# Two of GpSimd's seven decayed chunks moved into the next iteration, and one convolution step of VectorE moved behind a copy, in a gated delta-rule layer

## The chip, the cores and the metric

One Trainium2 chip, one of its cores. The metric is the device time of one execution in microseconds (us), median of the runs shown. Six queues matter here: TensorE (PE in the profile, PEld for its weight loads), VectorE (DVE), ScalarE (ACT), GpSimd (POOL), and SyncE (SP), which issues the loads from device memory. Each engine works through its own list of instructions in order and waits on semaphores that the others raise.

## The reference, cut to what matters

Two layers over 1024 tokens of width 256, each an attention-like part multiplied by a gate made by a mixture of experts. The change lies in the second layer's attention, a gated delta rule with 16 key heads, each serving two value heads. The step below is what a token does to a head's state; the kernel works on chunks of 128 tokens.

```python
mixed = hidden_states @ W_qkv
z = (hidden_states @ W_z).reshape(B, T, NV, DV)
...
conv = sum((xp[:, i:i + T, :] * conv_w[:, i] for i in range(KC)))
mixed = _silu(conv)
...
def step(S, xs):
    qt, kt, vt, gt, bt = xs
    S = S * jnp.exp(gt)[..., None, None]
    kS = jnp.einsum('bhk,bhkv->bhv', kt, S)
    S = S + bt[..., None, None] * kt[..., :, None] * (vt - kS)[..., None, :]
    o = jnp.einsum('bhk,bhkv->bhv', qt, S)
    return (S, o)
...
o = o * jax.lax.rsqrt(var + 1e-06) * norm_w * _silu(z)
return o.reshape(B, T, value_dim) @ W_out
```

## The kernel before, in words

The first layer and the second layer's experts come first. Then `stage_l1` runs a loop of 16 iterations, one for each key head with its two value heads; all that the change touches is this loop and the few instructions ahead of it. Nothing is scheduled by a planner: the order on each engine is written out by hand, one block of code for each engine, and the blocks meet in semaphores.

An iteration `i` has these stretches, in the order of TensorE's block (lines 1476 to 1621):

- **The turn of the iteration.** TensorE makes the last decay factors, the products of keys with keys and queries (L1492), turns the previous head's gated outputs (`turn_outputs`, L1360, two calls of four transposes for each half of the chunks) and multiplies them by the output weights (`project_out`, L1371). The second half of the outputs waits for `s_og`, which VectorE raises in `gate_outputs` (L1996), which in turn waits for `s_rr`, raised by GpSimd in `rsqrt_outputs` (L1830 to L1834).
- **The inverse of a triangular matrix** begins: row products (L1515), a chain of small VectorE steps (L2145, L2148).
- **The next head's projections**, `project(i + 1, n)`, eight of them (L1324), on weights `w_conv_st` that SyncE loads in this same iteration (L1298). The first of them waits for that load (`s_wc`, L1320).
- **Doublings of the inverse**, in two full levels and a last one. In the last one VectorE copies X from PSUM (L2195), TensorE multiplies by it (L1577), then turns the next head's keys (`turn_kq`, L1346), which waits for two finished convolutions (`s_cvd`).
- **Eight chunks** in sequence (L1584 to L1621), where the state S goes from TensorE to ScalarE to TensorE to VectorE and back. The gate's projection `project_z` is laid between.

GpSimd's block (lines 1903 to 1953) has in each iteration: `eps_q` (L1907), the scaled natural keys `k_nat_decayed` (L1914, four instructions of 128x512), a small copy of convolution taps (L1919), one step of the inverse (L1923), and then, along the eight chunks, `decayed(c)` for chunks 1 to 7 of the *next* head: two instructions each (L1840) that multiply keys and queries, out of `conv`, by a row of decays, `decay_rows`, into `kq_decayed`. Chunk c of the next head may be written when TensorE has read chunk c of this one, so `decayed(c)` waits for `s_su` (for c = 7 for `s_aw`, raised by the last product of the chunk loop, L1620). Behind `decayed(c)` comes `gate_z(c - 1)` (L1932), the product of outputs with silu(z); after the last one `rsqrt_outputs(i, 1)` and the copy `totals`.

SyncE's block (lines 1294 to 1303) has in each iteration this order:

```python
sp.wait_ge(s_kqe, i * 7 + 7)
decay_rows(m.egc_rows[bass.ds(2 * i + 2, 2), :])
sp.wait_ge(s_pj, i * 8 + 8)
sp.dma_start(wc[:]...).then_inc(s_wc, 16)
sp.wait_ge(s_zp, i * NC + 1)
sp.dma_start(wz[:]...).then_inc(s_wz, 16)
sp.wait_ge(s_op, i * 4 + 4)
sp.dma_start(wo[:]...).then_inc(s_wo, 16)
decay_factors(...)
```

So the load of the decay rows (L1263, 1 MB) waits until all seven chunks of `kq_decayed` are made (`s_kqe` is raised once for each chunk), and the loads of `w_conv_st` (L1298), `w_z_st` (L1300), `w_out_st` (L1302) and the log-decay factors are issued behind it. TensorE (L1583) and VectorE (L2170) wait for the same count of `s_kqe`, both much later in the iteration.

VectorE's block (lines 2113 to 2225) has the convolutions of the next head laid between its other work, popped from the list `todo` by `more(n)`. `conv_op(r, t, k)` with k = 0 is L1966, with k = 1 to 3 it is L1968, with k = 4 it is the last step with the tanh, L1977. In the doublings the calls are: five steps first, two behind the first level, three behind the second, then the two copies of X, one more step, and `silu_z(i, 0)`. The three are steps (1, 2), (1, 3) and (2, 0); the one behind X is (1, 4), which `turn_kq` waits for.

Of the kernel before, what the change touches and what calls it, by code (L numbers as in the profile page):

```python
# [23 lines left out]
NC = T // P  # L24
# [1035 lines left out]
FIRST = 4  # L1060
# [15 lines left out]
def stage_l1(nc, m, router1, w_ba, dt_bias, a_log, norm_w, w_tap, gu1, down1, w_conv, w_z, w_out, out):  # L1076

    with ExitStack() as ctx:
# [3 lines left out]
        def sem(name):  # L1082
            return ctx.enter_context(nc.semaphore(name))
# [128 lines left out]
        s_su, s_S, s_aw, s_o = sem("S_update"), sem("S_made"), sem("O_made"), sem("O_copied")  # L1212
# [586 lines left out]
        def _(pool):  # L1799
            g = nc.gpsimd  # L1800

            def passed():

                pool.sem_inc(s_passed, 1)
# [22 lines left out]
            def rsqrt_outputs(i, half):  # L1827
                of = slice(4 * half, 4 * half + 4)
                n = i * 6 + 3 * half
                g.tensor_scalar(ro[:, of], var[:, of], 1.0 / DK, None, ALU.mult).then_inc(s_rr, 1)  # L1830
                pool.wait_ge(s_rr, n + 7)
                g.tensor_tensor(ro[:, of], ro[:, of], epsq[:, of].unsqueeze(2).broadcast_to([P, 4, 2]), ALU.add).then_inc(s_rr, 1)
                pool.wait_ge(s_rr, n + 8)
                g.tensor_tensor(ro[:, of], ro[:, of], m.minus_half[:, 0:1].unsqueeze(2).broadcast_to([P, 4, 2]), ALU.pow).then_inc(s_rr, 1)  # L1834

            def decayed(c):

                at = slice(c * P, (c + 1) * P)
                for e in range(2):
                    op = g.tensor_tensor(kqe[:, e, :, at], cv[:, 0:2, at], egr[:, e, at].unsqueeze(1).broadcast_to([P, 2, P]), ALU.mult)  # L1840
                op.then_inc(s_kqe, 1)

            def totals(r):
                heads = slice(0, 2) if isinstance(r, int) else bass.ds(2 * r, 2)
                g.tensor_copy(scal[:, NAMES["etot"]], m.eg[:, 2, heads, :]).then_inc(s_etot, 1)
# [51 lines left out]
            pool.wait_ge(s_gcst, 96)  # L1897
            pool.wait_ge(s_egr, 16)
            passed()
            for c in range(1, NC):  # L1900
                decayed(c)
            passed()
            with pool.Fori(0, NK) as i:

                pool.wait_ge(s_acc, i * 16 + 16)
                passed()
                g.tensor_scalar(epsq[:], ss[:, 1, :], 1e-6 * DK, 1e-12 * DK, ALU.mult, ALU.add).then_inc(s_hm, 1)  # L1907
                pool.wait_ge(s_o, i * NC + 1)
                pool.wait_ge(s_kn, i * 2 + 2)
                passed()  # L1910
                for e in range(2):
                    for half in range(2):
                        of = slice(4 * half, 4 * half + 4)
                        op = g.tensor_tensor(ke[:, e, of], knat[:, of], m.eg[:, 1, bass.ds(2 * i + e, 1), of].rearrange("p h c -> p (h c)")  # L1914
                                             .unsqueeze(2).broadcast_to([P, NC // 2, P]), ALU.mult)
                    op.then_inc(s_ke, 1)
                pool.wait_ge(s_conv, i * 4 + 4)
                passed()
                g.tensor_copy(tap[:], m.taps[:, bass.ds(i + 1, 1), :, :].rearrange("p a b c -> p (a b) c")).then_inc(s_taps, 1)  # L1919

                pool.wait_ge(s_ch, i * SUBS + SUBS)
                pool.wait_ge(s_u, i * 4 + 4)
                g.tensor_tensor(pd[:, 1].rearrange("p c (b i) -> p c b i", i=BLK),  # L1923
                                px[:, NC:, :].unsqueeze(2).broadcast_to([P, NC, NB // 2, BLK]),
                                bmask4[:].unsqueeze(1).unsqueeze(3).broadcast_to([P, NC, NB // 2, BLK]), ALU.mult).then_inc(s_p1, 1)
                pool.wait_ge(s_ot, i * 4 + 4)

                def gate_z(c):
                    pool.wait_ge(s_var, i * 16 + 2 * c + 2)
                    pool.wait_ge(s_zs, i * NC + c + 2)  # L1930
                    oc = o[:, c].rearrange("p e n -> p (e n)")
                    g.tensor_tensor(oc, oc, zs[:, c, :], ALU.mult).then_inc(s_oz, 1)  # L1932

                pool.wait_ge(s_egr, i * 16 + 32)
                for c in range(1, NC):
                    if c < NC - 1:
                        pool.wait_ge(s_su, i * 14 + 2 * c + 1)
                    else:
                        pool.wait_ge(s_aw, i * NC + NC)
                    passed()  # L1940
                    decayed(c)
                    if c == 5:
                        pool.wait_ge(s_vn, i * 2 + 2)
                        pool.wait_ge(s_hm, i * 3 + 3)
                        pool.wait_ge(s_um, i + 1)
                        pool.wait_ge(s_rk, i * 5 + 1)
                        scalars(i + 1)
                    gate_z(c - 1)
                    if c == 4:
                        rsqrt_outputs(i, 0)  # L1950
                gate_z(NC - 1)
                rsqrt_outputs(i, 1)
                totals(i + 1)

        @block.vector
        def _(dve):
            step = Chain(dve, s_dve)

            def conv_op(r, t, k):

                if k == 0:
                    dve.wait_ge(s_raw, r * 8 + 2 * t + 2)
                    dve.wait_ge(s_taps, r + 1)
                at = TAPS - 1 - k
                if k == 0:
                    op = dve.tensor_scalar(cv[:, t, :], raw[:, t, at:at + T], tap[:, t, TAPS - 1:TAPS], None, ALU.mult)  # L1966
                elif k < TAPS:
                    op = dve.scalar_tensor_tensor(out=cv[:, t, :], in0=raw[:, t, at:at + T], scalar=tap[:, t, at:at + 1],  # L1968
                                                  in1=cv[:, t, :], op0=ALU.mult, op1=ALU.add)
                if k < TAPS - 1:  # L1970
                    op.then_inc(s_dconv, 1)
                    dve.wait_ge(s_dconv, r * 12 + t * 3 + k + 1)
                elif k == TAPS - 1:
                    op.then_inc(s_conv, 1)
                else:
                    dve.wait_ge(s_tc, r * 4 + t + 1)
                    dve.scalar_tensor_tensor(out=cv[:, t, :], in0=thc[:], scalar=1.0, in1=cv[:, t, :],  # L1977
                                             op0=ALU.add, op1=ALU.mult).then_inc(s_cvd, 1)
# [134 lines left out]
            with dve.Fori(0, NK) as i:  # L2113
# [51 lines left out]
                def more(n=1):  # L2165
                    for _ in range(n):
                        if todo:
                            conv_op(i + 1, *todo.pop(0))
# [3 lines left out]
                for lv in range(FIRST, LEVELS - 1):  # L2172
                    s, n0 = 1 << lv, 2 * (lv - FIRST)
                    for e in range(2):
                        dve.wait_ge(s_x, i * ND + n0 + e + 1)
                        made = ps[:, base(lv, e):base(lv, e) + 2, 0:NC * 16].rearrange("p b (j n) -> p b j n", n=32)
                        taken = xs32[:, e].rearrange("p (j b) n -> p b j n", b=2)
                        mask = lmask[:, lv - FIRST, :].unsqueeze(1).unsqueeze(1).broadcast_to([P, 2, NC // 2, 32])
                        dve.tensor_tensor(taken, made, mask, ALU.mult).then_inc(s_xt, 1)
                    for e in range(2):  # L2180
                        dve.wait_ge(s_y, i * ND + n0 + e + 1)
                        if lv == FIRST:
                            for b in range(2):
                                dst = qd[:, e, b::2].rearrange("p j (q t s) -> p j q t s", t=2, s=s)[:, :, :, 0, :]
                                made = ps[:, base(lv, e) + b, 0:NC * 16].rearrange("p (j q s) -> p j q s", j=NC // 2, s=s)
                                op = dve.tensor_tensor(dst, dst, made, ALU.subtract)
                            op.then_inc(s_yt, 1)
                        else:
                            dst = qd[:, e, :, 0:s].rearrange("p (j b) n -> p b j n", b=2)
                            made = ps[:, base(lv, e):base(lv, e) + 2, 0:NC * 16].rearrange("p b (j n) -> p b j n", n=s)  # L2190
                            dve.tensor_tensor(dst, dst, made, ALU.subtract).then_inc(s_yt, 1)
                    more(2 + lv - FIRST)
                for e in range(2):
                    dve.wait_ge(s_x, i * ND + NT + e + 1)
                    dve.tensor_copy(xs[HI, e], ps[HI, base(LEVELS - 1, e), :].rearrange("p (c n) -> p c n", c=NC)).then_inc(s_xt, 1)  # L2195
                more(1)
                silu_z(i, 0)

                def outputs(c):
# [100 lines left out]
```

## Time and profile before

| | us |
|---|---|
| median of 3 runs | 1956.76 |
| lowest and highest run | 1953.96, 1956.87 |
| the profiled execution | 1956.31 |
| its span in the trace | 1954.5 |
| busy in the span: TensorE | 1780.4 (91%) |
| VectorE, ScalarE, GpSimd | 1401.8, 991.1, 703.9 |

The profile is of one execution. Its span runs from the first to the last instruction in the trace; the execution's own time is 1.8 us longer. Times in the rows are from the start of the span. A timeline row merges neighbouring instructions of one line into one: its start, the time from the first one's start to the last one's end, engine, line, operation, shapes, count; in square brackets the idle time of the engine ahead of it and what ended that idle time. One iteration takes 77.95 us: the same instruction of GpSimd begins at 1181.17 and 1259.13.

### The profile page before, as it was taken

What the parts mean: (1) busy time and instruction counts of PE and PEld (TensorE: products, weight loads), DVE (VectorE), ACT (ScalarE), POOL (GpSimd) and SP (SyncE); (2) the same over time, 40 slices, a digit from 0 to 9 for tenths busy, and PEclk for the clock granted to TensorE, in tenths of its full rate; (3) what the DMA queues carried; (4) which work ended last, traced back from release to release, by engine and by line L of the source; (5) the groups of instructions that cost most, each with busy time, mean ns of one, the idle gap of its engine ahead of it and who ended that gap; (6) DMA issues with size and microseconds to landing.
All of it is one profiled execution on the core that took longest, in us unless ns stands there. A gap on an engine that the chain in (4) does not pass through costs nothing.

```text
span 1954.5 us, 43878 instructions
## 1 busy us (share of the span) xinstructions
PE 1780.4 (91%) x14838; PEld 1288.5 (66%) x14838; DVE 1401.8 (72%) x2477; ACT 991.1 (51%) x2744; POOL 703.9 (36%) x874
## 2 busy tenths in 40 slices
PE   4579888888699999999999999999999999999997
PEld 3247673333555578768777787687777876877776
DVE  5977772111467487887878878878888788888886
ACT  1012225777222256556556565565565665655654
POOL 5640003110220306155263362551633625516435
PEclk9899998999899999999999999999999999999999
DMA  6645672000113301010010110100101101001010
GB/s 252 222 148 184 192 198 67 24 21 1 60 38 95 96 8 45 0 43 20 23 43 0 43 43 0 43 27 17 43 0 43 43 0 43 37 7 43 0 65 21
DMA packets 76372, 112.40 MB, mean 58 GB/s; under 512 B 24332, under 2 KB 57756, under 8 KB 73122
## 3 DMA queue, kind: packets, MB, share of 16 engines
q1 hardware_dynamic: 72810, 102.95, 16.0%
q0 software_dynamic: 3072, 8.39, 1.3%
q10 hardware_dynamic: 446, 0.48, 0.1%
q8 instruction: 26, 0.43, 0.1%
q14 instruction: 18, 0.15, 0.0%
HBM read 86.22 MB, written 28.73 MB: 59 GB/s over the span
## 4 chain that ended last, share of the span: by engine, by line
PE 52%; POOL 7%; ACT 5%; DVE 4%; issue 4%; DMA 0%; ACTq 0%; POOLq 0%; DVEq 0%; SPq 0%
PE ps L1324 9%; PE ps L1381 4%; PE ps L1371 3%; PE ps L1515 3%; PE ps L1618 3%; POOL kq_decayed L1840 3%; PE ps L1605 3%; PE ps L1620 3%; PE ps L1589 3%; ACT gmask_Q L1760 2%; PE ps L1594 2%; PE ps L1555 2%; PE ps L1398 2%; PE ps L1408 2%; PE ps L1425 2%
## 5 line engine op out<-in xcount | busy, mean ns | idle before, releaser
L1840 POOL TENSOR_TENSOR kq_decayed<-conv,decay_rows 128x256 f32<-128x256 f32 x238 | 213.5, 918 | 459.2 <-PE ps L1618 459.2
L1968 DVE SCALAR_TENSOR_TENSOR conv<-raw,tap_st,conv 128x1024 f32<-128x1024 f32 x202 | 280.7, 1390 | 3.6
L1324 PE MATMUL ps<-xnT,w_conv_st 128*128 128x512 f32 x544 | 248.2, 600 | 0.2 <-issue 0.2
L817 DVE TENSOR_REDUCE m_part<-ps 128x1 f32<-128x640 f32 (+7 forms) x176 | 174.2, 1025 | 49.3 <-PE ps L668 36.4
L999 ACT ACTIVATE probs<-ps 128x1024 f32<-128x1024 f32 (+7 forms) x256 | 146.0, 661 | 44.5 <-PE ps L934 24.1
L1324 PEld LDWEIGHTS ps<-xnT,w_conv_st 128*128 128x128 f32 x544 | 99.2, 192 | 101.2 <-issue 96.7
L1381 PE MATMUL ps<-w_z_st,xnT 128*128 128x256 f32 x512 | 150.5, 396 | 0.0
L1639 ACT COPY raw<-ps 128x512 f32<-128x512 f32 x136 | 80.5, 592 | 125.8 <-PE ps L1324 125.0
L1371 PE MATMUL ps<-w_out_st,xn_nat 128*128 128x256 f32 x544 | 127.1, 388 | 6.4 <-ACT xn_nat L1672 6.4
L904 POOL DMA_INDIRECT slot_outputs<-scratch_slots_y,token_slots x32 | 30.6, 955 | 283.5 <-POOLq L497 187.3
L1026 DVE COPY oT<-ps 128x1024 f32<-128x1024 f32 x8 | 9.8, 1225 | 158.2 <-PE ps L921 158.2
L1753 ACT ACTIVATE v_nat<-ps,norm_k 128x128 f32<-128x128 f32 x256 | 69.5, 382 | 102.2 <-PE ps L1351 102.1
L1371 PEld LDWEIGHTS ps<-w_out_st,xn_nat 128*128 128x128 f32 x544 | 102.8, 194 | 25.6 <-issue 11.5
L934 PE MATMUL ps<-q_stack,k_stack 128*128 x384 | 99.8, 337 | 21.7 <-ACT probs L999 12.9
L645 PE MATMUL ps<-k_stack,q_stack 128*128 128x512 bf16 (+3 forms) x384 | 93.9, 335 | 25.8 <-DVE m_part L817 21.6
L1782 ACT COPY W<-ps 128x256 f32<-128x256 f32 x128 | 47.6, 372 | 133.7 <-PE ps L1605 132.5
L934 PEld LDWEIGHTS ps<-q_stack,k_stack 128*128 x384 | 35.8, 98 | 103.9 <-issue 73.0
L1923 POOL TENSOR_TENSOR gmask_Q<-a_own,block_mask_of_half 128x512 f32<-128x512 f32 x16 | 24.7, 1543 | 213.1 <-DVE a_own L2153 213.1
L1932 POOL TENSOR_TENSOR o<-o,silu_z 128x256 f32<-128x256 f32 x128 | 92.4, 727 | 19.6 <-ACT o_squares L1666 19.6
L2220 DVE SCALAR_TENSOR_TENSOR S<-S,unit_scalars,ps 128x128 f32<-128x128 f32 x192 | 58.1, 344 | 49.0 <-PE ps L1618 47.7
L1381 PEld LDWEIGHTS ps<-w_z_st,xnT 128*128 128x128 f32 x512 | 82.2, 190 | 10.0
L2201 DVE COPY o<-ps 128x256 f32<-128x256 f32 x128 | 54.4, 425 | 45.2 <-PE ps L1620 39.1
(356 smaller groups left out, 4365.4 us busy)
## 6 DMA issues: line engine op xcount, KB each, us to landing
decay_rows<-scratch_egc SPq DMA_DIRECT2D x17, 1024.0 KB, 4.6
w_conv_st<-in_w_conv SPq DMA_DIRECT2D x17, 512.0 KB, 5.3
scratch_slots_x<-yacc SPq DMA_DIRECT2D x8, 1024.0 KB, 14.7
slot_rows<-scratch_slots_x SPq DMA_DIRECT2D x16, 512.0 KB, 5.1
scratch_slots_y<-slot_outputs SPq DMA_DIRECT2D x16, 512.0 KB, 3.6
w_gate_up<-in_gu SPq DMA_DIRECT2D x8, 768.0 KB, 7.7
w_gate_up<-in_gu SPq DMA_DIRECT2D x32, 192.0 KB, 3.1
k_nat_decayed<-in_gu SPq DMA_DIRECT2D x22, 256.0 KB, 2.8
```

What stands on the lines that cost most here:

```text
L645: return pe.matmul(ps[:, bank, at:at + hi - lo], m.qst[:, REP * i + h, qt * P:(qt + 1) * P], m.kst[:, i, lo:hi], start=first, stop=last)
L817: dve.tensor_reduce(dst, src, AX.X, ALU.max).then_inc(s_max, 1)
L934: mm = pe.matmul(ps[:, b0 + done // HALF, 0:w], m.kst[:, bass.ds(i, 1), kt * P:(kt + 1) * P], m.qst[:, bass.ds(i * REP + h, 1), kt * P + d ...
L999: nc.scalar.activation(pr[:, kt % 2, h, 0:cols], ps[:, 2 * (n % 3):2 * (n % 3) + 2, :].rearrange("p b n -> p (b n)")[:, 0:cols], ACT.Exp, ...
L1324: mm = pe.matmul(ps[:, 6 + n % 2, :], wc[:, k, (n // 2) * P:(n // 2 + 1) * P], m.xnT[:, k, (n % 2) * HALF:(n % 2 + 1) * HALF], start=k == ...
L1371: mm = pe.matmul(ps[:, OUT_BANKS[n], (c % 2) * D:(c % 2 + 1) * D], oT[:, e, c * P:(c + 1) * P], wo[:, e, :], start=e == 0, stop=e == 1)
L1381: mm = pe.matmul(ps[:, 5, 0:256], m.xnT[:, k, c * P:(c + 1) * P], wz[:, k, :], start=k == 0, stop=k == KT - 1)
L1639: nc.scalar.copy(raw[:, n // 2, at:at + HALF], ps[:, 6 + n % 2, :]).then_inc(s_raw, 1)
L1753: nc.scalar.activation(vnat[:, e, c, :], ps[:, (6, 4)[e] + c // 4, (c % 4) * P:(c % 4 + 1) * P], ACT.Copy, scale=irk[:, c:c + 1]).then_inc ...
L1840: op = g.tensor_tensor(kqe[:, e, :, at], cv[:, 0:2, at], egr[:, e, at].unsqueeze(1).broadcast_to([P, 2, P]), ALU.mult)
L1932: g.tensor_tensor(oc, oc, zs[:, c, :], ALU.mult).then_inc(s_oz, 1)
L1968: op = dve.scalar_tensor_tensor(out=cv[:, t, :], in0=raw[:, t, at:at + T], scalar=tap[:, t, at:at + 1], in1=cv[:, t, :], op0=ALU.mult, op1 ...
```

## The change

GpSimd makes `decayed(c)` along the chunks for c = 1 to 5 only, and ahead of the loop too. Chunks 6 and 7 are made at the start of the iteration that uses them, behind the scaling of the natural keys (L1914) and ahead of the wait for the taps. `gate_z(5)` and `gate_z(6)` lose the `decayed` in front of them; the wait on `s_aw` stays, now in front of `gate_z(7)` alone. On VectorE, `more(2 + lv - FIRST)` was two and three steps for the two levels and is now two and two; `more(1)` behind the copies of X becomes `more(2)`, so that step (2, 0) goes from ahead of the copies to behind them.

```diff
@@ gpsimd, ahead of the loop
-            for c in range(1, NC):
+            for c in range(1, 6):
                 decayed(c)
@@ gpsimd, in the loop, behind the scaling of k
                     op.then_inc(s_ke, 1)
+                for c in (6, 7):
+                    decayed(c)
                 pool.wait_ge(s_conv, i * 4 + 4)
@@ gpsimd, along the chunks
                 for c in range(1, NC):
-                    if c < NC - 1:
+                    if c < 6:
                         pool.wait_ge(s_su, i * 14 + 2 * c + 1)
-                    else:
-                        pool.wait_ge(s_aw, i * NC + NC)
-                    passed()
-                    decayed(c)
+                        passed()
+                        decayed(c)
...
+                pool.wait_ge(s_aw, i * NC + NC)
                 gate_z(NC - 1)
                 rsqrt_outputs(i, 1)
                 totals(i + 1)
@@ vector, the doublings
-                    more(2 + lv - FIRST)
+                    more(2)
                 for e in range(2):
                     dve.wait_ge(s_x, i * ND + NT + e + 1)
                     dve.tensor_copy(xs[HI, e], ...).then_inc(s_xt, 1)
-                more(1)
+                more(2)
                 silu_z(i, 0)
```

## Rows read from the trace of the kernel before

**Rows 1.** TensorE's waits, 740 to 1930 us: us in total, times, longest.
```profile
PE ps L1360 <- DVE o L1996: 18.9, 15, 1.3
PE ps L1577 <- DVE X L2195: 5.5, 15, 0.4
```
**Rows 2.** Timeline of GpSimd at one turn of the iteration.
```profile
1308.94 3.38 POOL L1840 TENSOR_TENSOR kq_decayed<-conv,decay_rows 128x256 f32<-128x256 f32 x2
...
1312.98 1.41 POOL L1840 TENSOR_TENSOR kq_decayed<-conv,decay_rows 128x256 f32<-128x256 f32 x2
1314.35 1.42 POOL L1932 TENSOR_TENSOR o<-o,silu_z 128x256 f32<-128x256 f32 x2
...
1318.24 1.18 POOL L1907 TENSOR_SCALAR eps_q<-sumsq 128x8 f32<-128x8 f32 x1
```
**Rows 3.** Timeline of VectorE at the same turn.
```profile
1311.65 4.86 DVE L2122 TENSOR_TENSOR att_U<-ps,decay_P 128x512 f32<-128x512 f32 x8
1318.13 1.22 DVE L1996 TENSOR_TENSOR o<-o,o_rsqrt 128x1024 f32<-128x1024 f32 x1 [1.62 <-POOL o_rsqrt L1834]
1319.28 1.22 DVE L1977 SCALAR_TENSOR_TENSOR conv<-tanh_conv,conv 128x1024 f32<-128x1024 f32 x1
```
**Rows 4.** Timeline of TensorE at the same turn.
```profile
1319.41 1.09 PE L1360 MATMUL ps<-ident,o 128*128 128x128 f32 x8 [1.27 <-DVE o L1996]
...
1330.00 8.75 PE L1324 MATMUL ps<-xnT,w_conv_st 128*128 128x512 f32 x20
```
**Rows 5.** GpSimd's L1907 and L1914 over the span: ns min/median/max.
```profile
L1907 POOL TENSOR_SCALAR eps_q<-sumsq x16: 196/1176/1177, 667.3 to 1864.0; 128x8 f32<-128x8 f32 x16
...
L1914 POOL TENSOR_TENSOR k_nat_decayed<-k_nat,decays x64: 1031/1036/2015, 680.8 to 1869.1; 128x512 f32<-128x512 f32 x64
```
**Rows 6.** Timeline of GpSimd and VectorE where both use SBUF, instructions apart.
```profile
1302.19 0.73 POOL L1840 TENSOR_TENSOR kq_decayed<-conv,decay_rows 128x256 f32<-128x256 f32 x1
1302.25 1.74 DVE L1996 TENSOR_TENSOR o<-o,o_rsqrt 128x1024 f32<-128x1024 f32 x1
...
1302.87 1.71 POOL L1840 TENSOR_TENSOR kq_decayed<-conv,decay_rows 128x256 f32<-128x256 f32 x1
```
**Rows 7.** Timeline of SyncE's queue at the same turn.
```profile
1314.59 0.36 SPq L1263 DMA_DIRECT2D decay_rows<-scratch_egc  x1
1315.24 0.36 SPq L1298 DMA_DIRECT2D w_conv_st<-in_w_conv  x1
1315.84 0.33 SPq L1300 DMA_DIRECT2D w_z_st<-in_w_z  x1
1325.30 0.33 SPq L1302 DMA_DIRECT2D w_out_st<-in_w_out  x1
```
**Rows 8.** DMA issues: count, KB each, median us from issue to landing.
```profile
w_conv_st<-in_w_conv SPq DMA_DIRECT2D x17, 512.0 KB, 5.3
...
w_z_st<-in_w_z SPq DMA_DIRECT2D x16, 256.0 KB, 5.4
```
**Rows 9.** The issues of L1298 over the span.
```profile
DMA to landing us min/median/max: 5.2/5.3/6.1
```
**Rows 10.** Timeline of VectorE at the copies of X.
```profile
1275.78 0.75 DVE L1966 TENSOR_SCALAR conv<-raw,tap_st 128x1024 f32<-128x1024 f32 x1
1276.65 1.30 DVE L2195 COPY X<-ps 64x512 f32<-64x512 f32 x2
```
**Rows 11.** Timeline of TensorE at the copies of X.
```profile
1277.49 2.04 PE L1577 MATMUL ps<-decay_P,X 64*64 64x64 f32 x32 [0.36 <-DVE X L2195]
1279.47 1.09 PE L1346 MATMUL ps<-ident,conv 128*128 128x128 f32 x8
```
**Rows 12.** Timeline behind the last iteration, several engines.
```profile
1933.26 0.19 ACT L1666 ACTIVATION_READ_ACCUMULATOR o_squares<-o 128x1 f32 x1
...
1936.07 1.42 POOL L1932 TENSOR_TENSOR o<-o,silu_z 128x256 f32<-128x256 f32 x2
...
1941.99 1.26 PE L1360 MATMUL ps<-ident,o 128*128 128x128 f32 x8 [3.27 <-DVE o L1996]
```

## The prediction, made before the change was run

> **What bounds the kernel now.** I read the page first: TensorE is the busiest engine, and inside the loop of the 16 heads it hardly ever stops. So the second view is the list of its waits over the loop [rows 1]. Only two of its lines are things that this change touches. At each turn of an iteration TensorE waits 1.26 us for VectorE's `gate_outputs` (18.9 us in 15), and at each copy of X it waits 0.37 us (5.5 in 15). That is the whole prize inside the loop: 24 us. The third view is the timeline of each engine around these two waits, to see what stands in front of them.
>
> At the turn, GpSimd makes the two instructions of `decayed(6)`, a `gate_z`, `decayed(7)`, two more `gate_z` and the reciprocal roots, one behind the other [rows 2]. VectorE is through with its eight products at 1316.51 and then idles 1.62 us until the roots are there [rows 3]; TensorE idles 1.27 us behind VectorE [rows 4]. At X, VectorE makes a convolution step of 0.75 us, one that nobody waits for yet, and only then copies X [rows 10]; TensorE idles 0.36 us [rows 11].
>
> **The turn, part by part.** All times are those of one turn [rows 2 to 4]; the chunk loop ahead of it is left as it is.
>
> *GpSimd.* At 1308.94 `gate_z(6)` and `gate_z(7)` now stand where `decayed(6)` stood. Same shape (128x256), same VectorE work beside them, so I give the pair the same 3.38 us: to 1312.32 [rows 2]. From the end of the last `gate_z` (1315.77) to `eps_q` (1318.24) it was 2.47 us, and the roots are done 0.24 us ahead of that. So the roots are there at 1314.55 instead of 1318.00, and `eps_q` starts at 1314.79. It costs 0.20 us when nobody is in the way; the usual 1.18 us came from `gate_outputs` running beside it [rows 2, 3, 5]. The scaling of k then starts at 1315.06, four instructions of about 1.0 us [rows 5].
>
> *VectorE* no longer waits at 1316.51, as the roots are 2 us ahead. But now it meets the scaling of k. What happens then was seen earlier in the chunks: GpSimd starts at 1302.19, VectorE's `gate_outputs` at 1302.25 takes 1.74 instead of 1.22 us, and GpSimd's next instruction takes 1.71 instead of 0.73 [rows 6]. One stands still while the other works, and they take turns. The products of L2122 read PSUM and do not take part (GpSimd's pairs beside them keep 1.41 and 1.42 us [rows 2, 3]). So: second scaling to 1317.1, `gate_outputs` to 1318.2, third scaling to 1319.1, the last convolution step (L1977, 1.22 us [rows 3]) to 1320.2, fourth scaling to 1321.1. `gate_outputs` ends 1.15 us earlier than the 1319.35 of before. TensorE was ready at 1318.14, so its first transposes would start at 1318.25 instead of 1319.41, and by themselves the 15 turns would give back 1.15 us each: 17 us.
>
> *The moved pair.* `decayed(6)` and `decayed(7)` follow at 1321.1, four instructions at 1.41 us for two [rows 2]: to 1323.8. VectorE has only work on PSUM and one reduction in that time. GpSimd itself has time: its next task came 12.6 us later. **But `s_kqe` reaches its seventh count only here**, at 1323.8 instead of 1314.4, and SyncE's queue stands behind it: decay rows, then `w_conv_st`, `w_z_st`, `w_out_st` and the factors. The decay rows were issued 0.20 us behind the count and `w_conv_st` 0.65 us later [rows 7], and `w_conv_st` landed 5.3 us after its issue [rows 8], 1320.5, with 9.5 us to spare before TensorE used it at 1330.00 [rows 4]. Now: 1323.8 + 0.2 + 0.65 + 5.3 = 1329.95. TensorE, 1.15 us ahead, wants it at 1328.85. It stops there for 1.1 us and starts the projections about where it did, plus some 0.1 us as the start is no longer overlapped with the transposes ahead. I take +0.05 us for each of 15 turns: **+0.8 us**. The gain at the outputs is eaten by the load.
>
> Bounds: with the load at 5.2 and GpSimd 0.4 us quicker the turn gives 0.45 us (−6.8 in all); with 5.6 us, between the median and the longest, 6.1 [rows 9], and GpSimd as much slower by 0.2 us, it costs 0.55 (+8). The other loads are wanted a long time later: `w_z_st` at the doublings' end, `w_out_st` and the decay rows in the next chunk loop or turn. `s_ke` is raised earlier than before. The taps' copy (L1919) comes a microsecond later, and VectorE wants the taps at its five steps some 12 us later. In the first iteration the projections start later against the loads, and I count nothing for it.
>
> **The copies of X.** Without step (2, 0) the copies can start 0.85 us earlier (from 1275.8 instead of 1276.65 [rows 10]), so TensorE's 0.36 us go away [rows 11]. Next in line is `turn_kq`, which wants the finished step (1, 4). That step now has two copies (1.30 us) and step (2, 0) in front of it, in another order but with the same sum: it ends at about 1279.15, TensorE would be free for it at 1279.11, so it starts about 1279.2 instead of 1279.47. I take 0.27 us for each of 16 iterations: **−4.3 us** (bounds 0, if step (1, 4) ends where it did, and 0.36 each, −5.8). `silu_z(i, 0)`, behind the two steps, ends no later, as VectorE's work up to it is the same.
>
> **The end.** Behind the last iteration the chain is the same but nothing follows: no scaling of k, no load. `gate_z(7)` can start when its squares are summed, 1933.45, and end at 1934.2 instead of 1937.49 [rows 12]. The roots, `gate_outputs` and the last transposes (1941.99) hang on it directly: **−3.3 us** (−4.4 if TensorE, no longer idle for 3.27 us, makes the last products quicker; −2 if VectorE's other work comes in between).
>
> Sum: 0.8 − 4.3 − 3.3 = −6.8 us on the profiled execution's 1956.31, which is 0.45 us under the median of the runs shown: 1949.5. A measurement of this kernel can tell about 0.2% (3.9 us) from no change, so this is faster, by little.
>
> **The rivals.**
>
> *The load is in time.* If GpSimd gets through earlier, the whole 1.15 us stays: −17 − 4.3 − 3.3, 1931.5. For it speaks that `w_conv_st` had 9.5 us of slack; against it that the seventh count moves by 9.4. It needs the load 1.1 us earlier than I have it, and no row allows more than half of that. Half way is likelier: 1940.
>
> *The load is later still, and the kernel slower.* Until now `w_out_st` was issued 10 us behind `w_z_st` [rows 7]. Now SyncE issues it right behind, since the output products it waits for are done by then. If the 256 KB of `w_out_st` take their share while `w_conv_st` is on its way, that is up to 0.7 us: `w_z_st` is as large and landed at 1321.24, 0.70 us behind `w_conv_st` [rows 7, 8]. Then a turn costs 0.75 us, 11.3 in all, against 7.6 of gains: +3.7, 1960. It decides from 0.5 us a turn on. Against it: `w_z_st` is already issued 0.6 us behind `w_conv_st` and lands behind it, as if in order. The Trainium skill, in "DMA: Bandwidth & Descriptors", section "Issuing engines are not separate DMA queues", has DMAs of all issuing engines interleave on the same 16 engines; by that alone the third load would slow the first. Its section "Two DMAs through the same engine are not ordered" has descriptors of one queue start in order; by that it would not.
>
> *The second part does nothing.* If step (1, 4) ends no earlier than before, `turn_kq` starts where it did; with the turn at +0.25 us (3.8) the sum is about +0.5: 1957, no change.
>
> **How the numbers follow.** My forecast, load late by just about what is won: 0.53, own range 1944 to 1954. In time or half way (1931 to 1944): 0.17. Nothing (1953 to 1959): 0.17. Later still (1959 to 1964): 0.13. Faster by over 0.2% (under 1952.9) takes the first rival and most of the forecast: 0.63; within 0.2%: 0.23; slower: 0.14. The range that leaves out about one in ten on either side is 1939 to 1959.
>
> **What would show it.** In the new profile: VectorE no longer waits for `o_rsqrt` at L1996, which takes 1.6 to 1.8 us instead of 1.22; TensorE's wait at L1360 is gone or 0.1 us, and in its place stands a wait of about 1.1 us at L1324 for the DMA of `w_conv_st`, 15 times; SyncE issues the decay rows some 9.4 us later in the iteration; the wait at L1577 is gone and a shorter one, up to 0.1 us, stands at L1346 for L1977; the last transposes come 3.3 us earlier against the last chunk. No wait at L1324 would prove me wrong to the good side, one over 1.6 us to the bad side.

## The result, and the profile after

The changed kernel takes 1970.36 us, median of 10 runs (1966.21 to 1973.93), against 1956.82 of the kernel before in as many (1953.96 to 1959.99). The ratio is 1.0068 with a 95% interval of 1.0057 to 1.0080: slower by 13.5 us. I had forecast 1949.5, faster by a third of a per cent, with a range up to 1959. The profiled execution takes 1970.97 us, its span is 1969.2.

First TensorE's waits over the loop, as in [rows 1]: us in total, times, longest.

```profile
PE ps L1324 <- DMA w_conv_st<-in_w_conv: 27.7, 15, 2.1
PE ps L1346 <- DVE conv L1978: 5.2, 15, 0.4
```

Both waits of [rows 1] are gone. In place of 18.9 us behind `gate_outputs` stand 27.7 us behind the load of `w_conv_st`, in place of 5.5 us behind the copies of X stand 5.2 us behind the convolution step that `turn_kq` needs. All four are in 15 turns or 15 copies: the change did what it says, and each wait moved to the next thing in line.

The timeline of GpSimd at one turn, which answers to [rows 2]:

```profile
1318.64 4.77 POOL L1934 TENSOR_TENSOR o<-o,silu_z 128x256 f32<-128x256 f32 x4
...
1325.88 0.20 POOL L1907 TENSOR_SCALAR eps_q<-sumsq 128x8 f32<-128x8 f32 x1
1326.16 6.00 POOL L1914 TENSOR_TENSOR k_nat_decayed<-k_nat,decays 128x512 f32<-128x512 f32 x4
1332.12 2.79 POOL L1840 TENSOR_TENSOR kq_decayed<-conv,decay_rows 128x256 f32<-128x256 f32 x4
```

Four `gate_z` stand there in a row, not three. From their start to the end of the moved pair it is 1334.91 − 1318.64 = 16.27 us. `eps_q` takes 0.20 us instead of 1.18, as expected, and the scaling 6.00 us for four instructions, of which about 2 us are VectorE's two steps in between.

VectorE at the same turn ([rows 3]) no longer waits:

```profile
1322.04 4.86 DVE L2123 TENSOR_TENSOR att_U<-ps,decay_P 128x512 f32<-128x512 f32 x8
1326.82 1.46 DVE L1997 TENSOR_TENSOR o<-o,o_rsqrt 128x1024 f32<-128x1024 f32 x1
1328.20 2.06 DVE L1978 SCALAR_TENSOR_TENSOR conv<-tanh_conv,conv 128x1024 f32<-128x1024 f32 x1
```

`gate_outputs` takes 1.46 (I had 1.6 to 1.8) and the convolution step 2.06 us instead of 1.22 each: they take turns with the scaling of k.

SyncE's queue ([rows 7]):

```profile
1335.11 0.36 SPq L1263 DMA_DIRECT2D decay_rows<-scratch_egc  x1
1335.76 0.36 SPq L1298 DMA_DIRECT2D w_conv_st<-in_w_conv  x1
1336.36 0.33 SPq L1300 DMA_DIRECT2D w_z_st<-in_w_z  x1
1336.88 0.33 SPq L1302 DMA_DIRECT2D w_out_st<-in_w_out  x1
```

Here the reader sees the new order of things: 0.20 us behind the end of the moved pair the decay rows are issued, and `w_out_st` follows 0.5 us behind `w_z_st`, where 9.5 us lay between them before. The median landings ([rows 8]), KB each and us:

```profile
w_conv_st<-in_w_conv SPq DMA_DIRECT2D x17, 512.0 KB, 5.4
```

And TensorE ([rows 4, 11]), at this turn and at the copies of X behind it:

```profile
1317.77 0.71 PE L1620 MATMUL ps<-W,att_U 128*128 128x128 f32 x4
...
1328.39 1.04 PE L1360 MATMUL ps<-ident,o 128*128 128x128 f32 x8
...
1338.26 1.04 PE L1351 MATMUL ps<-ident,conv 128*128 128x128 f32 x8
1341.15 8.85 PE L1324 MATMUL ps<-xnT,w_conv_st 128*128 128x512 f32 x20 [1.85 <-DMA w_conv_st<-in_w_conv]
...
1366.28 2.08 PE L1577 MATMUL ps<-decay_P,X 64*64 64x64 f32 x32
1368.71 1.09 PE L1346 MATMUL ps<-ident,conv 128*128 128x128 f32 x8 [0.35 <-DVE conv L1978]
```

From the last chunk's product (L1620) to the first of these transposes it is 10.62 us, 12.04 before, and no wait stands ahead of them any more: the second half of the outputs is early, as meant. Then the load: 1335.76 + 5.4 = 1341.16, and TensorE starts at 1341.15, 1.85 us after it could have. VectorE around the copies of X ([rows 10]):

```profile
1362.49 2.60 DVE L1969 SCALAR_TENSOR_TENSOR conv<-raw,tap_st,conv 128x1024 f32<-128x1024 f32 x2
1365.12 1.30 DVE L2196 COPY X<-ps 64x512 f32<-64x512 f32 x2
1366.46 0.76 DVE L1967 TENSOR_SCALAR conv<-raw,tap_st 128x1024 f32<-128x1024 f32 x1
1367.35 1.23 DVE L1978 SCALAR_TENSOR_TENSOR conv<-tanh_conv,conv 128x1024 f32<-128x1024 f32 x1
```

The copies come right behind the second step, and L1577 starts without a wait. But step (1, 4), L1978, is now last of the three, ends at 1368.58, and `turn_kq` starts 0.13 us behind it.

Twelve of the fourteen iterations between the second issue of `w_conv_st` and the last take 78.49 to 78.99 us, 78.81 in the mean, against 77.96 before: 0.85 us more for each.

The other two take 80.75 and 80.61 us. In them the wait is 2.06 and 1.94 us, and behind it the products run slower, though behind four other waits of 1.97 to 1.99 us they did not; first the timeline row of the one at 1260, then the granted clock of the stretch (third number from the end, as a share of 2.4 GHz) and of the one that follows.

```profile
1260.61 10.55 PE L1324 MATMUL ps<-xnT,w_conv_st 128*128 128x512 f32 x20 [2.06 <-DMA w_conv_st<-in_w_conv]
```
```profile
1261.00:1264.50 3.50, 3.50 (x5) 1.35 (x4) 3.02 (x15) 0.45 (x1) 0.00 (x0) 0.52 0.06 21
1265.00:1268.50 3.50, 3.50 (x10) 1.59 (x9) 2.77 (x5) 1.17 (x2) 1.54 (x1) 1.00 0.00 0
```

The same twenty products take 10.55 instead of 8.85 us; TensorE was granted 1.2 GHz for nearly all of the first stretch and 2.4 GHz in the second; ahead of it it had been idle for 2.06 us. In the loop of the kernel before the granted clock was 1.00 in every stretch of 10 us from 740 to 1930.

The end, which answers to [rows 12]:

```profile
1950.47 2.78 POOL L1934 TENSOR_TENSOR o<-o,silu_z 128x256 f32<-128x256 f32 x4
...
1951.76 0.19 ACT L1666 ACTIVATION_READ_ACCUMULATOR o_squares<-o 128x1 f32 x1
...
1953.54 5.38 PE L1371 MATMUL ps<-w_out_st,xn_nat 128*128 128x256 f32 x16 [1.62 <-ACT xn_nat L1672]
...
1958.75 1.04 PE L1360 MATMUL ps<-ident,o 128*128 128x128 f32 x8
...
1960.71 3.72 PE L1371 MATMUL ps<-w_out_st,xn_nat 128*128 128x256 f32 x16 [0.92 <-ACT xn_nat L1672]
```

From the last squares to the end of the span it is 17.4 us, 21.2 before: 3.8 us won. In sum: 15 turns of 0.85 us (12.8), two falls of the clock (1.94 and 1.80 us over the mean of the others, 3.7), −3.8 at the end, and 1.3 us by which the loop began later in this execution (its first scaling of k starts at 682.10 against 680.77): 14.0 of the 14.7 us between the two spans.

### The profile page after: what moved, and what is told of

It reads as the page before. It is cut to its first block, busy times and chain, and to the rows that moved or that the text cites. A ratio compares the mean times of both kernels' runs of the same rounds, so it can differ in the third digit from the quotient of the medians.

```text
span 1969.2 us, 43826 instructions
## 1 busy us (share of the span) xinstructions
PE 1785.1 (91%) x14838; PEld 1287.0 (65%) x14838; DVE 1416.8 (72%) x2477; ACT 992.2 (50%) x2744; POOL 703.6 (36%) x870
## 4 chain that ended last, share of the span: by engine, by line
PE 40%; DVE 8%; ACT 7%; POOL 7%; issue 6%; DMA 4%; SPq 1%; ACTq 0%; DVEq 0%; POOLq 0%
PE ps L1324 10%; DMA w_conv_st<-in_w_conv 4%; POOL k_nat_decayed L1914 4%; PE ps L1381 4%; PE ps L1618 3%; PE ps L1605 3%; PE ps L1620 3%; DVE att_U L2123 3%; PE ps L1589 2%; ACT gmask_Q L1760 2%; POOL kq_decayed L1840 2%; PE ps L1594 2%; PE ps L1555 2%; PE ps L1398 2%; PE ps L1408 2%
## 5 line engine op out<-in xcount | busy, mean ns | idle before, releaser
L1840 POOL TENSOR_TENSOR kq_decayed<-conv,decay_rows 128x256 f32<-128x256 f32 x234 | 181.4, 798 | 495.3 <-PE ps L1618 495.3
L1324 PE MATMUL ps<-xnT,w_conv_st 128*128 128x512 f32 x544 | 252.7, 609 | 28.6 <-DMA w_conv_st<-in_w_conv 27.7
L1324 PEld LDWEIGHTS ps<-xnT,w_conv_st 128*128 128x128 f32 x544 | 100.0, 193 | 135.4 <-issue 103.2
L1934 POOL TENSOR_TENSOR o<-o,silu_z 128x256 f32<-128x256 f32 x128 | 120.7, 958 | 19.6 <-ACT o_squares L1666 19.6
L1914 POOL TENSOR_TENSOR k_nat_decayed<-k_nat,decays 128x512 f32<-128x512 f32 x64 | 95.9, 1528 | 17.2 <-DVEq L2111 16.0
L1978 DVE SCALAR_TENSOR_TENSOR conv<-tanh_conv,conv 128x1024 f32<-128x1024 f32 x67 | 94.4, 1409 | 2.3
```

The costliest lines, as they stand in the source:

```text
L1324: mm = pe.matmul(ps[:, 6 + n % 2, :], wc[:, k, (n // 2) * P:(n // 2 + 1) * P], m.xnT[:, k, (n % 2) * HALF:(n % 2 + 1) * HALF], start=k == ...
```

## The experiments

**Each half of the change alone.** First the pair alone, VectorE's steps as before:

```diff
-                    more(2)
+                    more(2 + lv - FIRST)
...
-                more(2)
+                more(1)
                 silu_z(i, 0)
```

> The changed kernel with VectorE's part undone: three convolution steps ahead of the copies of X again, one behind. Theory (the late load of w_conv_st is the whole price, and the moved step gives nothing because turn_kq waits for step (1, 4) in either order): as the changed kernel, 1970 us within 2, a wait of 1.7 to 2.1 us at L1324 in 15 turns, and the wait of 0.36 us at L1577 back in place of the one at L1346. Rival A (the moved step costs something, since TensorE now waits 0.35 us at L1346): 5 us faster than the changed kernel, 1965. Rival B (the moved step gives the 4.3 us that I predicted and the load costs more than it seems): 1974 to 1975.

Measured: 1974.4 us (1967.98 to 1980.33, 6 runs), ratio to the kernel before 1.0091 (1.0068 to 1.0114). TensorE's waits in its profile:

```profile
PE ps L1324 <- DMA w_conv_st<-in_w_conv: 29.3, 15, 2.2
PE ps L1577 <- DVE X L2196: 5.5, 15, 0.4
```

The pair carries the whole loss. The time is a little over what the theory gave (1970 within 2) and stands where rival B has it, in which the moved step was worth 4.3 us. But the two kernels' runs overlap, so 1970 and 1974 are not told apart, and the profiled executions speak against that rival: the iterations are of the two lengths of the changed kernel, 80.6 to 80.7 us in four of them instead of two, and the other ten take 78.91 us in the mean, 0.1 and not 0.27 more than the 78.81 of the changed kernel.

Then the moved step alone, on the kernel before (the reverse of the diff above):

> The kernel before with VectorE's part of the change alone. Theory: no change, 1957 within 2; the wait of 0.36 us at L1577 goes, one of about 0.35 us appears at L1346. Rival A (the step costs): 1959 to 1962. Rival B (as I predicted, 0.27 us in each of 16 iterations): 1952.5.

Measured: 1956.7 us, ratio 0.9996 (0.9978 to 1.0013). No change, and the wait is where the theory has it. The interval by itself just leaves room for my 4.3 us; the fourteen iterations do not, with 77.96 us in the mean as before.

```profile
PE ps L1360 <- DVE o L1996: 18.8, 15, 1.3
PE ps L1346 <- DVE conv L1977: 5.2, 15, 0.3
```

So the second half of the change is worth nothing by itself: 0.37 us at the copies of X become 0.35 us at `turn_kq`. My 4.3 us were not there.

**The load taken away.** If the late load is the price, SyncE's order is the cure:

```diff
             with sp.Fori(0, NK) as i:
-                sp.wait_ge(s_kqe, i * 7 + 7)
-                decay_rows(m.egc_rows[bass.ds(2 * i + 2, 2), :])
                 sp.wait_ge(s_pj, i * 8 + 8)
                 sp.dma_start(wc[:]...)
                 sp.wait_ge(s_zp, i * NC + 1)
                 sp.dma_start(wz[:]...)
+                sp.wait_ge(s_kqe, i * 7 + 7)
+                decay_rows(m.egc_rows[bass.ds(2 * i + 2, 2), :])
```

> The changed kernel with SyncE's order changed: w_conv_st and w_z_st are issued at the head of the iteration, and only then the wait for the seven chunks and the decay rows. Theory (the late load is the price): the wait at L1324 is gone, each of 15 turns is 1.15 us shorter than before the change, the end 3.5 us shorter: 1936 within 3. Rival C (the price is VectorE held up by GpSimd's scaling and moved pair at the turn, L1997 and L1978 lengthened, and the load only shows it): little gained, 1962 to 1970, with another wait in place of the one at L1324.

Measured: 1934.19 us (1931.32 to 1935.64), ratio 0.9883 (0.9864 to 0.9902). VectorE is held up at the turn exactly as in the changed kernel, 1.45 and 2.06 us:

```profile
1309.40 1.45 DVE L1997 TENSOR_TENSOR o<-o,o_rsqrt 128x1024 f32<-128x1024 f32 x1
1310.77 2.06 DVE L1978 SCALAR_TENSOR_TENSOR conv<-tanh_conv,conv 128x1024 f32<-128x1024 f32 x1
```

and yet the loss is gone, with 22 us of gain behind it: an iteration takes 76.71 us, 1.25 less than before the change. The rival that saw the price in VectorE being blocked falls. The load also takes less time there, where the 1 MB of decay rows is not issued just ahead of it:

```profile
w_conv_st<-in_w_conv SPq DMA_DIRECT2D x17, 512.0 KB, 3.4
```

That is 2.0 us less than in the changed kernel. By an estimate from these rows, `w_conv_st` issued behind the same wait, but ahead of the decay rows, would be there 0.65 + 2.0 us earlier, more than the wait of 1.85 us; this order was not run.

The other way to bring the load forward leaves SyncE alone and puts the pair first:

```diff
+                for c in (6, 7):
+                    decayed(c)
                 for e in range(2):
                     for half in range(2):
...
                     op.then_inc(s_ke, 1)
-                for c in (6, 7):
-                    decayed(c)
```

> The changed kernel with the moved pair of decayed chunks ahead of the scaling of k instead of behind it; SyncE's order as in the change. The count that SyncE waits for is then full some 4 to 5 us earlier (two or three of the scaling's four microseconds and one of VectorE's blocking steps no longer lie ahead). Theory: the load lands by about 1327 of the turn looked at, ahead of the 1328.9 at which TensorE wants it, and the time is that of e3_loads_first within 2, about 1936 to 1938. Rival C (blocking of VectorE is the price): the pair now runs right beside gate_outputs, as long a blocking as before, so 1962 to 1970.

Measured: 1934.04 us (1928.63 to 1937.55), ratio 0.9886 (0.9865 to 0.9907), the same as the one before. GpSimd's row shows the pair, lengthened by VectorE beside it, 4.83 instead of 2.79 us:

```profile
1303.57 4.83 POOL L1840 TENSOR_TENSOR kq_decayed<-conv,decay_rows 128x256 f32<-128x256 f32 x4
```

It ends 5.1 us after the start of `eps_q` (1303.29); in the changed kernel the pair ended 9.0 us after it (1334.91 against 1325.88). Those 3.9 us are more than the wait of 1.85.

**Controls.** SyncE's new order on the kernel before, same edit as in e3:

> The kernel before with SyncE's order of e3_loads_first alone. Theory: the load of w_conv_st had 9.5 us of slack there, so an earlier one gives nothing: 1956 within 2. Rival D (part of the gain of e3_loads_first came from the earlier loads themselves, less traffic at the turn): 1950 or less.

Measured: 1955.74 us, ratio 0.9996 (0.9984 to 1.0007). The earlier load is worth nothing where it was in time.

And SyncE's loads made late, with GpSimd and VectorE as before:

```diff
             with sp.Fori(0, NK) as i:
                 sp.wait_ge(s_kqe, i * 7 + 7)
+                sp.wait_ge(s_op, i * 4 + 4)
                 decay_rows(m.egc_rows[bass.ds(2 * i + 2, 2), :])
```

> The kernel before with one more wait at the head of SyncE's iteration: for the last output product (s_op), so that the decay rows are issued at about 1325.3 of the turn looked at and w_conv_st at 1325.95. GpSimd and VectorE are as before. Theory: w_conv_st lands at 1331.3, TensorE wants it at 1330.0; 1.35 us and 0.1 us for the start, in 15 or 16 iterations, 20 to 23 us: 1976 to 1980, and up to 7 us more if the granted clock falls in some of the turns as in the changed kernel. Rival C (GpSimd's pair beside VectorE is what costs): no change, 1956.

Measured: 1979.47 us (1976.92 to 1988.76), ratio 1.0128 (1.0108 to 1.0149).

```profile
PE ps L1325 <- DMA w_conv_st<-in_w_conv: 20.2, 15, 1.8
PE ps L1361 <- DVE o L1997: 18.7, 15, 1.3
```

The wait is 20.2 us in 15, as worked out, and stands beside the old one at the transposes, which is untouched. Fourteen iterations take 79.56 us in the mean, 1.60 more than before. In this execution, with no wait over 1.8 us, the granted clock behind the waits was 1.00 throughout the loop.

**The instruction that my sum had left out.** In GpSimd's list I had counted three `gate_z` behind the scalars of the next head; the code and the rows have four. One is taken away here, so chunk 5's outputs stay without their gate:

```diff
-                    gate_z(c - 1)
+                    if c == 6:
+                        pool.wait_ge(s_var, i * 16 + 2 * c)
+                        pool.wait_ge(s_zs, i * NC + c + 1)
+                        pool.sem_inc(s_oz, 1)
+                    else:
+                        gate_z(c - 1)
```

> The changed kernel without GpSimd's product of chunk 5's outputs with silu(z) (gate_z(5)), which leaves that chunk's outputs ungated; its count is raised all the same. It measures what one instruction of 0.7 us ahead of the count costs, the one that my sum had left out. Theory: the load follows GpSimd's list one to one, each of 15 turns is 0.7 us shorter, 10.5 us, and the two falls of the granted clock may go with the shorter wait (another 3.6): 1956 to 1960. Rival (the load lands when the DMA queue lets it, not when GpSimd is through): 1970.

Measured: 1954.7 us (1952.12 to 1968.0), a little under the 1956 to 1960 expected, ratio 1.0001 (0.9986 to 1.0017). TensorE waits 16.1 us for the load in 15 turns instead of 27.7, and the fourteen iterations take 78.16 us in the mean, 0.65 less than the 78.81 of the changed kernel's twelve:

```profile
PE ps L1324 <- DMA w_conv_st<-in_w_conv: 16.1, 15, 1.3
```

The clock did not fall in the loop. One instruction of 0.7 us, out of sight of TensorE, moves the whole kernel from 13.5 us slower to no change: in the profiled executions 15 × 0.65 = 9.8, and 3.7 for the two falls.

**A version that beats both.** What is left in e3 is the wait for step (1, 4). It can go directly behind the copies of X:

```diff
-                        + [(2, 0), (1, TAPS), (2, 1), (2, 2), (2, 3), (3, 0), (2, TAPS), (3, 1)])
+                        + [(1, TAPS), (2, 0), (2, 1), (2, 2), (2, 3), (3, 0), (2, TAPS), (3, 1)])
```

> e3_loads_first with the two convolution steps behind the copies of X swapped, so that (1, 4), which turn_kq waits for, comes right behind the copies and (2, 0) after it. Theory: the wait of 0.35 us at L1346 goes in 16 iterations, 5 us: 1929 within 2. Rival (step (1, 4) then waits for ScalarE's tanh, or silu_z(i, 0) comes too late for the second chunk's projection): 1934, with a new wait in place of the old one.

Measured: 1928.13 us (1923.26 to 1929.79), ratio 0.9844 (0.9829 to 0.9860): 28 us faster than the kernel before, 42 faster than the change as it was made. An iteration takes 76.32 us, 0.39 less than in e3. VectorE and TensorE there:

```profile
1343.08 1.31 DVE L2196 COPY X<-ps 64x512 f32<-64x512 f32 x2
1344.83 1.23 DVE L1978 SCALAR_TENSOR_TENSOR conv<-tanh_conv,conv 128x1024 f32<-128x1024 f32 x1 [0.45 <-ACT tanh_conv L1645]
```
```profile
1344.23 2.07 PE L1577 MATMUL ps<-decay_P,X 64*64 64x64 f32 x32
1346.24 1.09 PE L1346 MATMUL ps<-ident,conv 128*128 128x128 f32 x8
```

Step (1, 4) does wait for ScalarE's tanh, 0.45 us, but ends at 1346.06 and `turn_kq` starts at 1346.24 with no wait.

## Why the prediction was wrong, point by point

*The mechanism at the turn* was the one on record: VectorE's wait for the roots gone, `gate_outputs` and the convolution step taking turns with the scaling of k, TensorE's wait at L1360 gone, the seventh count of `s_kqe` some 10 us later, and a wait for `w_conv_st` at L1324 in 15 turns instead. e3, e5 and e6 show that this load is the price at the turn, and with it gone (e3) the iterations are 1.25 us shorter than before, so no other price of that size stands beside it.

*The size was off, at the step "At 1308.94 `gate_z(6)` and `gate_z(7)` now stand where `decayed(6)` stood".* The `gate_z` that starts at 1308.26, ahead of `decayed(6)`, belongs to chunk 4; the one between `decayed(6)` and `decayed(7)` belongs to chunk 5. My list of GpSimd's work names it ("a `gate_z`"), my sum left it out; in the trace of before it is this row:

```profile
1312.28 0.73 POOL L1932 TENSOR_TENSOR o<-o,silu_z 128x256 f32<-128x256 f32 x1
```

So three of them follow, not two, and the roots, the scaling, the moved pair, SyncE's issue and the landing are all 0.7 us later than I had them. In the time frame of the prediction (10.40 us between the rows of L1620 for the last chunk, 1317.77 here and 1307.37 in the trace of before) the pair ends at 1324.5 where I had 1323.8, and TensorE starts at 1330.75 where I had 1329.95 and 0.1 for the start. With the gain of the turn and the price of the load so nearly equal, each 0.1 us of GpSimd's list is 1.5 us of the kernel, and 0.7 us are the 10 us that e8 measures. I had put a rival there, "the load is later still", with its point of decision at 0.5 us a turn; the turn did cost more than that, 0.85, but by GpSimd's list and not by the third load, and 1970 lies beyond the 1959 to 1964 of that rival and every other stretch that I had given a chance. The wait of 1.85 us, where I had 1.1, is past the 1.6 that I had named as the sign to the bad side. The load itself landed in 5.4 us against 5.3, with `w_out_st` issued 1.12 us behind it. By the Trainium skill's "DMA: Bandwidth & Descriptors", section "Issuing engines are not separate DMA queues", DMAs interleave, and by that alone the third load would have slowed `w_conv_st`. Its section "Two DMAs through the same engine are not ordered" has descriptors of one queue of one DMA engine start in order, and the trace goes with that.

*The copies of X: −4.3 us forecast, 0 measured* (e2). The step that failed is "it ends at about 1279.15 ... so it starts about 1279.2 instead of 1279.47". The work is the same in either order, but not the time: from the start of the two steps ahead to the end of step (1, 4) it is 6.09 us now (1362.49 to 1368.58) and was 5.95 before (1273.27 to 1279.22).

```profile
1273.27 2.60 DVE L1968 SCALAR_TENSOR_TENSOR conv<-raw,tap_st,conv 128x1024 f32<-128x1024 f32 x2
...
1277.99 1.23 DVE L1977 SCALAR_TENSOR_TENSOR conv<-tanh_conv,conv 128x1024 f32<-128x1024 f32 x1
```

So in the time frame of the prediction step (1, 4) ends at 1279.36, and TensorE, which starts 0.13 us behind it, at 1279.49: not 0.27 us earlier than 1279.47. This was my third rival, at 0.17, right in this part and not in its total of 1957.

*The falls of the clock* in the loop were not in the prediction at all: 3.7 us in the profiled execution, in two of the six turns whose wait was 1.94 to 2.06 us.

*The end: −3.3 us forecast, −3.8 measured*, by another road: that the two are close is luck. The last transposes start 1.7 us earlier against the last squares, not 3.3: 6.80 us behind them, 8.54 before. The four `gate_z` there, one more than I had counted, end 1.3 us behind the squares, where I had 0.75; and the sixteen output products ahead of the transposes took 5.38 us at a granted clock of 0.67 and then 0.50, where they took 3.69 at 1.00 before, so that the transposes, at 1958.75, come directly behind them and not behind `gate_outputs`. What made up for it are the last sixteen products, 3.72 us at 1.00 against 6.46 at 0.50 to 0.62:

```profile
1944.04 6.46 PE L1371 MATMUL ps<-w_out_st,xn_nat 128*128 128x256 f32 x16 [0.78 <-ACT xn_nat L1672]
```

That these might get quicker stood only in my bound of −4.4.

In sum, from −6.8 us to +13.5: 0.7 us in 15 turns (10.5), the copies (4.3), the clock (3.7), the landing's 0.1 us in 15 turns (1.5). That makes 20.0, with the loop's later start (1.3) and the end (−0.5) 20.8, against 20.3 between the medians and 21.5 in the profiled execution (14.7 + 6.8).

## What to carry to other kernels

A queue that issues loads in order hangs on its first wait: when work is moved behind other work, list what the semaphore it raises releases, down to the last load in that queue, and put loads that do not need it ahead of the wait. When a gain and the wait that takes its place come out nearly equal, count the instructions on the path one by one from the code and not from a glance at the timeline, and take the sum as undecided. A step moved from in front of one consumer to in front of the next gave nothing here; ask which of the two the next consumer really needs, and put that one first.

## What the hardware showed that I had not expected

Two nearly equal waits can differ in what follows. Behind waits of 1.3 us (the old one) and up to 1.8 us (e6) TensorE kept a granted clock of 1.00 in all turns. In the changed kernel six of the fifteen waits were of 1.94 to 2.06 us: behind two, 2.06 and 1.94, the granted clock fell to 1.2 GHz during the products, which cost another 1.7 us (10.55 against 8.85); behind the four of 1.97 to 1.99 us it kept 1.00. In the profiled execution of e1 five of fifteen turns fell, behind waits of 1.93 to 2.20 us, and five with waits of 1.97 to 2.05 did not. At the end of the kernel, behind the same 1.62 us of idle, the sixteen products took 3.69 us before and 5.38 in the changed kernel. So the length of the wait alone does not tell which turns fall, and these runs do not settle what does.
